# A quantised FFN activation turned by DMA transposes instead of TensorE transposes and ScalarE copies

### Which function is being tuned?

```python
def fp4_quant_dequant(x):
    xb = x.reshape(shape[:-1] + (shape[-1] // BLOCK, BLOCK))     # BLOCK = 16
    scale = jnp.max(jnp.abs(xb), axis=-1, keepdims=True) / 6.0
    scale = jnp.maximum(scale, jnp.float32(1e-12))
    xn = xb / scale
    idx = jnp.searchsorted(_MID, jnp.abs(xn))
    q = _GRID[idx] * jnp.sign(xn) * scale
    return q.reshape(shape)

def fp4_linear(x, w):
    return jnp.einsum('bsk,nk->bsn', fp4_quant_dequant(x), fp4_quant_dequant(w))

# x: (16, 3, 256, 256), txt: (16, 512, 256); w_gate, w_up: (704, 256); w_down: (256, 704)
h = jnp.concatenate([tok(x), txt], axis=1)                       # (16, 768, 256)
h = h + attention(layernorm(h), Wq, Wk, Wv, Wo)
y = layernorm(h)
h = h + fp4_linear(silu(fp4_linear(y, w_gate)) * fp4_linear(y, w_up), w_down)
```

### What was edited?

`hq` gets a buffer of its own, with each half padded from 704 to 768 columns by zeros that are written once. The two halves of a tile lie behind each other, and one DMA transpose issued from the sync engine's queue turns all 12 blocks of 128x128 into `hqT`, which now has room for both tiles of a slot and lies in `stage`, the buffer that the weights used at the start. The down product waits for the transpose's semaphore. GpSimd's next values for the same tile wait for the transpose before. The turns on TensorE, the copies on ScalarE and their semaphores are gone, and so are the waits that kept the banks of `turn` apart for them. The last chunk of the inner dimension is now padded at its end; before, it overlapped the chunk ahead of it and the overlapping rows of `dT` were zero.

```diff
-CHUNKS = [c * P for c in range(KC - 1)] + [INNER - P]
-OVERLAP = KC * P - INNER
+LAST = INNER - (KC - 1) * P
...
-        hq = ffn_v[:, :, :].bitcast(F16).rearrange("p t (q n) -> p t q n", q=2)
+        hq = sb("hq", [P, 2, 2, KC * P], F16)
...
-        hqT = sb("hqT", [P, 2, KC, P], F16)
...
+        hqT = stage[:, 0:3].rearrange("p a n -> p (a n)").bitcast(F16)\
+            .rearrange("p (t q c n) -> p t q c n", t=2, q=2, c=KC)
...
-        turn16 = turn[:, :, :].bitcast(F16)[:, :, 0:KC * P]
...
@@ sync @@
+            def turn_hq(f, t):
+                sp.wait_ge(ffn_quantised, 4 * f + 2 * t + 2)
+                sp.sem_inc(hq_released, 1)
+                sp.dma_start_transpose(hqT[:, t].rearrange("p q c t -> p (q c) t"),
+                                       hq[:, t].rearrange("p q n -> p (q n)")).then_inc(hq_turned[t], 16)
+
             def slot(J, b, j, par):
+                if there(J, -4):
+                    turn_hq(J - 4, 0)
                 part = (j + 1) % PAIRS
                 if part < 2 and there(J, 4):
...
                     sp.dma_start(h[:, (par + dp) % 2, 2 + 2 * part:4 + 2 * part, :],
...
+                if there(J, -4):
+                    turn_hq(J - 4, 1)
                 if j == 0 and has_batch(b + 2):
...
@@ gpsimd @@
+            nc.gpsimd.memset(hq[:, :, :, INNER:KC * P], 0.0).then_inc(consts_ready, 1)
...
-            nc.gpsimd.tensor_scalar(ident16[:], ident[:], 1.0, 0.0, ALU.mult, ALU.add).then_inc(consts_ready, 1)
...
             def ffn_value_of(f, t):
                 pool.wait_ge(ffn_rounded, 2 * f + t + 1)
-                times_blocks(hq[:, t, 0], ffn_r[:, 2], ffn_s_hi[:, t]).then_inc(ffn_quantised, 1)
-                times_blocks(hq[:, t, 1], ffn_r[:, 2], ffn_s[:, t, 4]).then_inc(ffn_quantised, 1)
+                if there(f, -1):
+                    pool.wait_ge(hq_turned[t], 16 * f)
+                times_blocks(hq[:, t, 0, 0:INNER], ffn_r[:, 2], ffn_s_hi[:, t]).then_inc(ffn_quantised, 1)
+                times_blocks(hq[:, t, 1, 0:INNER], ffn_r[:, 2], ffn_s[:, t, 4]).then_inc(ffn_quantised, 1)
@@ scalar, in slot, for each of the two tiles @@
-                if there(J, -4):
-                    turned_copy(hq_out, turn16, hq_turned, 2 * (J - 4) + 1, hq_taken)
...
@@ tensor @@
                 def turn_prob(t):
                     pe.wait_ge(exp_ready, 2 * J + t + 1)
                     if t:
                         pe.wait_ge(prob_lo, 2 * J + 1)
-                    elif there(J, -4):
-                        pe.wait_ge(hq_taken, 2 * (J - 4) + 2)
...
-                def turn_hq(f, t):
-                    for q in range(2):
-                        pe.wait_ge(ffn_quantised, 4 * f + 2 * t + q + 1)
-                        for c, at in enumerate(CHUNKS):
-                            last = nc.tensor.matmul(turn16[:, q, c * P:(c + 1) * P], hq[:, t, q, at:at + P],
-                                                    ident16[:], start=c == 0, stop=True, is_transpose=True,
-                                                    skip_group_check=True)
-                    last.then_inc(hq_turned, 1)
-
                 def down(f, t, bank):
-                    pe.wait_ge(hq_taken, 2 * f + t + 1)
+                    pe.wait_ge(hq_turned[t], 16 * f + 16)
                     for c in range(KC):
-                        last = mm3(rows[:, bank, 0:D], [hqT[:, q, c, :] for q in range(2)],
+                        last = mm3(rows[:, bank, 0:D], [hqT[:, t, q, c, :] for q in range(2)],
                                    [dT[:, q, c, :] for q in range(2)], c == 0, c == KC - 1)
                     last.then_inc(down_ready, 1)
...
-                    turn_hq(J - 4, 0)
                 if there(J, 0):
                     energies(1)
                 if there(J, -2) or there(J, 3):
-                    if there(J, -4):
-                        pe.wait_ge(hq_taken, 2 * (J - 4) + 1)
-                    elif there(J, -1):
+                    if there(J, -1):
                         pe.wait_ge(prob_lo, 2 * (J - 1) + 2)
...
-                    turn_hq(J - 4, 1)
...
@@ vector @@
-                            nc.vector.memset(dT[0:OVERLAP, part, KC - 1, :], 0.0).then_inc(zeros_ready, 1)
+                            nc.vector.memset(dT[LAST:P, part, KC - 1, :], 0.0).then_inc(zeros_ready, 1)
```

More of the change, by code:

```diff
@@ L81, in early_fusion_kernel @@
         neg_ident = sb("neg_ident", [P, P], F16)
-        ident16 = sb("ident16", [P, P], F16)
         half_pow = sb("half_pow", [P, 2])
@@ L219, in early_fusion_kernel @@
         ffn_quantised = sem("ffn_quantised")
-        hq_turned = sem("hq_turned")
-        hq_taken = sem("hq_taken")
+        hq_released = sem("hq_released")
+        hq_turned = [sem("hq_turned_a"), sem("hq_turned_b")]
         down_ready = sem("down_ready")
@@ L478, in square @@
                         .then_inc(squared, 1)
-                hq_out = hqT[:, :].rearrange("p q k t -> p q (k t)")
                 prep, dp = PREP[j], 1 - par
@@ L506, in slot @@
                     silu(0, 0)
-                if there(J, -4):
-                    turned_copy(hq_out, turn16, hq_turned, 2 * (J - 4) + 2, hq_taken)
                 if there(J, 3):
@@ L557, in flip_row @@
                 for c, s in enumerate(starts):
-                    last = flip(src[:, s:s + P], turn_flat[:, c * P:(c + 1) * P], c % 4 == 0)
+                    n = min(P, src.shape[1] - s)
+                    last = flip(src[:, s:s + n], turn_flat[0:n, c * P:(c + 1) * P], c % 4 == 0)
                 return last
@@ L618, in weight @@
                         else:
-                            last = flip_row(wbuf[:, k * INNER:(k + 1) * INNER], CHUNKS)
+                            last = flip_row(wbuf[:, k * INNER:(k + 1) * INNER], range(0, INNER, P))
                         last.then_inc(w_turned, 1)
@@ L772, in slot @@
                 if there(J, 0):
[L773 to L777, removed]
+                    if there(J, 3):
+                        pe.wait_ge(xn_lo, J + 3 + 1)
+                    if there(J, -2):
+                        pe.wait_ge(xq_lo, J - 2 + 1)
                     turn_prob(0)
```

### What did one profiled run look like?

The page is one execution under the profiler, slowest core; times in us unless marked ns, Lnnn a source line. Parts: engine busy times, 40 slices in busy tenths (PEclk is TensorE's granted clock), DMA queues, the critical chain, the costliest instruction groups (busy, mean ns, idle before and its releaser), DMA issues.

```text
span 1867.3 us, 30718 instructions
## 1 busy us (share of the span) xinstructions
PE 1416.8 (76%) x10450; PEld 1023.6 (55%) x10450; DVE 1631.2 (87%) x3871; ACT 847.1 (45%) x1095; POOL 885.5 (47%) x608
## 2 busy tenths in 40 slices
PE   1236577788778788878778787878778887889975
PEld 1114355556556566556556565556556655667653
DVE  0675779999999999999999999899999999998876
ACT  0214254545536364545536354545536454555421
POOL 1443534554545554454544555455554545454433
PEclk6557789989999999989989999989999899999998
DMA  2010010101001010101001010101001010000000
GB/s 83 34 51 25 6 38 14 38 20 37 21 19 46 12 43 21 37 22 36 22 19 46 12 42 22 37 21 36 24 18 47 12 40 24 12 12 13 6 12 17
DMA packets 33093, 51.35 MB, mean 28 GB/s; under 512 B 1670, under 2 KB 16294, under 8 KB 32934
## 3 DMA queue, kind: packets, MB, share of 16 engines
q1 hardware_dynamic: 32934, 49.26, 7.9%
HBM read 36.67 MB, written 12.58 MB: 26 GB/s over the span
## 4 chain that ended last, share of the span: by engine, by line
DVE 48%; issue 25%; PE 16%; ACT 4%; POOL 4%; DMA 2%; DVEq 1%; SPq 0%; POOLq 0%; ACTq 0%
DVE ffn_s_hi L1004 8%; PE gu L542 6%; PE energy L542 5%; DVE gated L979 4%; DVE ffn_s L828 4%; PE rows L542 4%; DVE prob L966 2%; DMA img<-in_x_dram 2%; DVE stats L1120 2%; DVE xn L1030 2%; DVE yT L865 2%; POOL rstd L386 2%; DVE stats L1069 1%; DVE ffn_r L856 1%; DVE ffn_r L843 1%
## 5 line engine op out<-in xcount | busy, mean ns | idle before, releaser
L542 PE MATMUL gu<-gT,xqT 128*128 128x352 f16 x1152 | 229.6, 341 | 218.7 <-DVE gated L979 218.1
L471 ACT ACTIVATE gated<-gu,w_size 128x352 f32<-128x352 f32 x192 | 106.3, 554 | 526.8 <-PE gu L542 522.7
L348 POOL TENSOR_TENSOR ffn_v<-ffn_r,ffn_s_hi 128x704 f16<-128x704 bf16 x96 | 131.9, 1374 | 363.2 <-DVE ffn_r L860 363.2
L542 PEld LDWEIGHTS gu<-gT,xqT 128*128 128x128 f16 x1152 | 110.3, 103 | 293.9 <-DVE gated L979 236.4
L542 PE MATMUL energy<-xnT,yT 128*128 128x512 f16 (+1 forms) x1152 | 233.1, 358 | 14.6 <-issue 7.3
L542 PE MATMUL gu<-uT,xqT 128*128 128x352 f16 x1152 | 241.8, 354 | 0.0
L542 PE MATMUL rows<-vo,probT 128*128 128x256 f16 x1728 | 217.5, 283 | 9.3 <-DVE vo L865 9.3
L542 PE MATMUL rows<-dT,hqT 128*128 128x256 f16 x1728 | 208.1, 276 | 17.1 <-DVE yT L865 12.3
L542 PEld LDWEIGHTS rows<-vo,probT 128*128 128x128 f16 x1728 | 176.4, 102 | 43.9 <-DVE vo L865 10.7
L542 PEld LDWEIGHTS rows<-dT,hqT 128*128 128x128 f16 x1728 | 168.8, 99 | 47.7 <-DVE yT L865 19.2
L458 ACT CAST probT<-turn 128x768 f16<-128x768 f32 x192 | 152.9, 796 | 81.9 <-PE turn L552 75.7
(11 more groups left out here) (138 smaller groups left out, 2996.5 us busy)
## 6 DMA issues: line engine op xcount, KB each, us to landing
img<-in_x_dram SPq DMA_DIRECT2D x16, 768.0 KB
out_dram<-res SPq DMA_DIRECT2D x48, 256.0 KB, 2.1
img<-in_x_dram SPq DMA_DIRECT2D x32, 381.0 KB
h<-in_txt_dram SPq DMA_DIRECT2D x32, 256.0 KB, 2.7
w_in<-in_L_ffn_w_gate_dram SPq DMA_DIRECT2D x1, 704.0 KB
w_in<-in_L_ffn_w_up_dram SPq DMA_DIRECT2D x1, 704.0 KB
w_in<-in_L_ffn_w_down_dram SPq DMA_DIRECT2D x1, 704.0 KB
w_in<-in_L_attn_Wq_dram SPq DMA_DIRECT2D x1, 256.0 KB, 2.8
```

What stands on the lines that cost most here:

```text
L348: return nc.gpsimd.tensor_tensor(o.rearrange("p (n k) -> p n k", k=BLK), a.rearrange("p (n k) -> p n k", k=BLK), s.unsqueeze(2).broadcast_ ...
L471: nc.scalar.activation(gated[:, t, a * HALF:(a + 1) * HALF], gu[:, 0, 0:HALF], ACT.Silu, scale=w_size[:, 2, 0:1]).then_inc(silu_ready, 1)
L542: return nc.tensor.matmul(o, l, r, start=first, stop=last)
```

### What were the times without the change?

| | before |
|---|---|
| time, median of 3 runs | 1865.27 us (1863.56 to 1868.07) |
| profiled execution, span | 1867.3 us (no other time of its own is recorded) |
| VectorE (DVE) busy | 1631.2 us (87%) |
| TensorE (PE) busy | 1416.8 us (76%) |
| GpSimd (POOL) busy | 885.5 us (47%) |
| ScalarE (ACT) busy | 847.1 us (45%) |
| PE turns of `hq` (L678), 1152 | 81.9 us busy |
| ACT copies `hqT<-turn` (L458), 96 | 137.5 us busy, 1432 ns each |
| DMA queue q1 | 32934 packets, 49.26 MB, 7.9% of 16 engines' span |

### Did it help?

The edit cost 7.6% of the run time.

The kernel after takes 2007.16 us (median of 4 runs, 2006.49 to 2010.47) against 1865.8 us for the kernel before (median of 4 runs as well): a ratio of 1.0758, 95% interval 1.0735 to 1.0781, 141 us more. The span of its profile is 2005.8 us against 1867.3.

A forecast was written before the change was run, and what follows sets the result against it. The prediction took VectorE to bound the loop and summed +26 us for late transposes, +8 for the last slots and -10 for shorter waits to +24 us: 1888 us, between 1845 and 2010.

The forecast's parts named there:

- that the change adds only the transpose's own landing time: FFN tile, between GpSimd's low half and VectorE's residual: the change adds a DMA landing, hidden if within 6.9 us.
- the sum: Whole kernel: +26 us for late transposes, +8 for the last slots, -10 for shorter `row_max` waits, +24 us together.
- That a transpose lands in 7.5 us, 0.6 us too late in 44 slots, 26 us: First tile of some 44 steady slots: the transpose lands in 7.5 us, 0.6 us late, stalling VectorE, 26 us.
- the 72 ns: Sync engine's queue before the change: price per packet, by which a transpose's 1536 pieces over 16 engines take 6.9 us.
- That VectorE bounds the loop and that little comes back from TensorE and ScalarE, 10 us at most: Steady slots: VectorE 90% busy or more; of 23.3 us of `row_max` waits on the energies at most 10 come back.
- the way further up: Slots of the loop: a transpose of 10 us or more would cost 3 us per slot, 140 us in all.
- That the last slots, without attention to fill them, cost 8 us, a guess: Last slots, with no attention to fill them: charged with another 8 us, a guess.

### Why was the prediction right in direction and wrong in size?

The main cause: once per image, the two loads of its edge rows, of 127 partitions each, occupy about one sixteenth of the DMA (a share of 0.07 at 24 GB/s) for some 30 us, and the change put the FFN's transposes, which the down product waits for, behind them. In the 12 slots (a slot is the time of one pair of tiles) after an image load VectorE then stands idle for about 11 us (49.77 us per slot instead of 38.70); these are 134.7 us of the 138.5 us by which the span grew. With the edge loads cut into 112 and 15 partitions, the same bytes, that slot took 38.80 us and the kernel 1838.93 instead of 2007.16; 34.6 us of this gain came from the start, where the first image is waited for, and the kernel before gains them with the same cut too. The Trainium skill says on the page "DMA: Bandwidth & Descriptors", section "Why a DMA increments its semaphore by 16 and not by 1", that such a transfer uses the largest number of engines up to 16 that divides the outermost dimension of both its sides, and one engine for 127 partitions. The trace agrees, with a DMA share of 0.07 and 24 GB/s behind the body of the load; which engine it is, it does not show.

- **The step that failed: that the change adds only the transpose's own landing time.** Here it also waited for the edge loads ahead of it: a transpose whose values were ready at 963.90 us was issued only at 974.88. In the 12 slots after an image load such delays made VectorE wait 131.9 us, which the sum did not have. The kernel before showed it already: its output store, the first transfer behind the edge loads, took 10.89 us to issue, and since nothing waited for it, no row of waits named it. The prediction went by the median landing of a text load (2.7 us), which says nothing about the one slot in three with an image load.
- **That a transpose lands in 7.5 us, 0.6 us too late in 44 slots, 26 us: wrong too.** It lands in 3.7 us at the median. In the steady slots that do not follow an image load the down product waits for nothing, and their times are unchanged (31.56 against 32.03 us, 34.23 against 34.15). The size of the pieces, an assumption of 128 values, was about right: with the transposes on a queue of their own that queue carried 150528 packets for 96 transposes, 1568 each, 251 bytes on average. The price was not: 17.4% of 16 engines in a span of 1965.1 us makes 36 ns a packet, half of the 72 ns that I took from packets of 1.5 KB on average.
- **That VectorE bounds the loop and that little comes back from TensorE and ScalarE, 10 us at most: right.** VectorE's wait for the energies fell from 23.3 to 19.0 us. With the edges cut in both kernels, the one with DMA transposes took 1838.93 us and the one with TensorE's and ScalarE's turns 1834.26, though TensorE was busy 63 us and ScalarE 130 us less.
- **That a transpose of 10 us or more would cost 140 us, named as the way further up: the total came out by luck, the mechanism did not.** It was priced as 3 us in each slot; it was 11 us in each of the 12 slots after an image load.
- **That the last slots, without attention to fill them, cost 8 us, a guess: near.** The last ten took 260.8 us against 255.5, and 262.4 against 253.8 with the edges cut in both kernels.
- The sum itself, +24 us on 1865.27, gives 1889 us where 1888 is written.

The sync engine's blocked queue is only a part of the loss. With the transposes issued from ScalarE's queue and the edge loads uncut, the kernel took 1970.2 us, 37 us less, with landings of up to 11.9 us. The same page of the Trainium skill, section "Issuing engines are not separate DMA queues", says that transfers of all issuing engines run on the same 16 DMA engines and interleave. The run agrees: on ScalarE's queue a transpose behind the edge loads was issued 1.6 us after its values were ready, against 11.0 us on the sync engine's, and it still needed 12 us until the product could start.

### What carries over to other kernels?

Before a dependency is moved from an engine to a DMA, read the timeline of the queue that will carry it, slot by slot, and look for issues that last long: here a queue that nobody waited on hid two loads that blocked it for 30 us. A DMA share that stays near one sixteenth (0.07 here) points to a transfer on a single engine. Cutting its 127 partitions into a multiple of 16 and a remainder removed the stall here, and gave the unchanged kernel 1.6%, all of it before the first pair was done. Work taken from engines that the bounding engine does not wait for brought nothing here: 63 us of TensorE's and 130 us of ScalarE's left the time within 0.3% of where it was.

### What did the runs show of the hardware that I had not expected?

- The issue of a transfer can last nearly as long as a transfer ahead of it, which for an edge load is about 16 us (an estimate, 381 KB at 24 GB/s): 14.48 us for an edge load, 14.85 us for the store behind it, 15.121 us for a transpose in the store's place, against 0.3 to 1.4 us otherwise.
- A DMA transpose of 128x1536 float16 values within on-chip memory takes 1.4 us to issue and lands 3.7 us after the issue began, 0.8 us later than a 256 KB load from memory (2.9 us in the same run).
- The stall costs a second time on TensorE: it did nothing from 968.7 to 982.3 us, its granted clock was 0.59 between 971 and 975 us and 0.50 (1.2 GHz of 2.4) between 975 and 983, and the down product that followed took 3.62 us instead of 2.13.
